# Row gathers spread beside the scatters, and four buffers for tile results, in a mixture-of-experts stage

### Which function is being tuned?

```python
# x: (4, 512, 256) f32. Layer 0: two attentions and a feed-forward, then an int8-weight product;
# layer 1: cross attention, then the mixture of experts below. Each is added to x after a layernorm.
def _L1_ffn_ref(x, router_w, gate_up_w, down_w, shared_gate_w, shared_up_w, shared_down_w):
    N_EXPERTS = 16; TOP_K = 2; EXPERT_DIM = 256; SHARED_DIM = 512
    ...
    logits = jnp.einsum('btc,ec->bte', x, router_w)
    top_vals, top_idx = jax.lax.top_k(logits, TOP_K)
    gates = jax.nn.sigmoid(top_vals)
    ...
    w_full = jnp.zeros((N, E), dtype=x.dtype).at[jnp.arange(N)[:, None], sel].add(gw)
    gu = jnp.einsum('nc,ech->neh', xf, gate_up_w)
    gate, up = jnp.split(gu, 2, axis=-1)
    h = jax.nn.silu(gate) * up
    out_all = jnp.einsum('neh,ehc->nec', h, down_w)
    moe = jnp.einsum('ne,nec->nc', w_full, out_all).reshape(Bb, Tt, C)
    ...
    shared = jnp.einsum('bts,cs->btc', jax.nn.silu(sg) * su, shared_down_w)
    return moe + shared
...
x = x + _L1_ffn_ref(_layernorm(x, axis=-1), ...)
```

### What was edited?

Of 47 gathers, ten instead of 32 are issued ahead of the scatters, and one stands behind each of the scatters 0 to 36; 16 rows tiles are held instead of 32. The tile results `yt` have four buffers instead of two, with one semaphore each for the landings, and the counts that SyncE waits for are computed for four. The branch in which SyncE waits for the scatter just before, whatever the expert, now goes up to scatter 4 instead of 2. The number of gathers in flight stays eight under another name.

```diff
--- before.py
+++ after.py
@@ -1454,8 +1454,10 @@
         def sem(name):
             return phase.enter_context(nc.semaphore(name))
 
-        NX = 32
-        ROWS_SEM = 8
+        NX = 16
+        AHEAD = 10
+        IN_FLIGHT = 8
+        NY = 4
         LATE = B - EARLY_SHARED
         w_gu = sb("w_gu", [P, NE, KD, 2 * EH], F32)
         w_dn = sb("w_dn", [P, NE, EH // P, D], F32)
@@ -1486,7 +1488,7 @@
         sgt = sb("sgt", [P, 2, EH], F32)
         ht = sb("ht", [P, 2, EH], F32)
         hTt = sb("hTt", [P, 2, EH // P, P], F32)
-        yt = sb("yt", [P, 2, D], F32)
+        yt = sb("yt", [P, NY, D], F32)
         bank = [phase.enter_context(nc.psum_tensor(f"ebank{i}", [P, 512], F32)) for i in range(8)]
 
         w_in = sem("w_in")
@@ -1501,7 +1503,7 @@
         y_full = sem("y_full")
         y_read = sem("y_read")
         chain2 = sem("chain2")
-        xr_in = [sem(f"xr_in{i}") for i in range(ROWS_SEM)]
+        xr_in = [sem(f"xr_in{i}") for i in range(IN_FLIGHT)]
         xT_full = sem("xT_full")
         xT_read = sem("xT_read")
         gu_full = sem("gu_full")
@@ -1511,7 +1513,7 @@
         hT_read = sem("hT_read")
         yt_full = sem("yt_full")
         yt_read = sem("yt_read")
-        sum_out = [sem(f"sum_out{i}") for i in range(2)]
+        sum_out = [sem(f"sum_out{i}") for i in range(NY)]
         rows_out = sem("rows_out")
         landings_ready = sem("landings_ready")
         apart = sem("apart")
@@ -1535,14 +1537,14 @@
                     sp.dma_start(o[b], acc[:, b * QT:(b + 1) * QT, :]).then_inc(rows_out, 16)
                 sp.wait_ge(landings_ready, 1)
                 for s in range(1, TILES):
-                    last = sum_out[(s - 1) % 2]
-                    if s <= 2:
+                    last = sum_out[(s - 1) % NY]
+                    if s <= NY:
                         sp.wait_ge(last, 16)
                     else:
                         sp.wait_ge(last, sp.value_load(landings[0:1, s:s + 1], min_val=16, max_val=8 * TILES))
                     sp.sem_inc(apart, 1)
-                for i in range(2):
-                    sp.wait_ge(sum_out[i], 16 * ((TILES + 1 - i) // 2))
+                for i in range(NY):
+                    sp.wait_ge(sum_out[i], 16 * ((TILES + NY - 1 - i) // NY))
 
             @block.gpsimd
             def _(pool):
@@ -1551,7 +1553,7 @@
                 pool.iota(iota_p[:, :], [[0, 1]], base=0, channel_multiplier=1,
                           allow_small_or_imprecise_dtypes=True).then_inc(consts, 1)
                 pool.memset(table[:, :, :], NOWHERE).then_inc(consts, 1)
-                pool.iota(landed[0:1, 1:TILES + 2], [[16, (TILES + 1) // 2], [0, 2]], base=0, channel_multiplier=0,
+                pool.iota(landed[0:1, 1:TILES + 2], [[16, (TILES + 1) // NY], [0, NY]], base=0, channel_multiplier=0,
                           allow_small_or_imprecise_dtypes=True).then_inc(consts, 1)
                 for t in range(TT - QT, TT):
                     for k in range(2):
@@ -1566,25 +1568,27 @@
                 pool.wait_ge(token_ready, 1)
 
                 def rows(s):
-                    if s >= ROWS_SEM:
-                        pool.wait_ge(xr_in[s % ROWS_SEM], 16 * (s // ROWS_SEM))
+                    if s >= IN_FLIGHT:
+                        pool.wait_ge(xr_in[s % IN_FLIGHT], 16 * (s // IN_FLIGHT))
                     if s >= NX:
                         pool.wait_ge(xT_full, s - NX + 1)
                     pool.indirect_dma_start(xr[:, s % NX, :], None, tokens_of,
-                                            bass.IndirectOffsetOnAxis(token[:, s:s + 1], 0)).then_inc(xr_in[s % ROWS_SEM], 16)
-
-                for s in range(NX):
+                                            bass.IndirectOffsetOnAxis(token[:, s:s + 1], 0)).then_inc(xr_in[s % IN_FLIGHT], 16)
+
+                for s in range(AHEAD):
                     rows(s)
+                gathered = AHEAD
                 pool.wait_ge(rows_out, 16 * B)
                 for s in range(TILES):
                     if s:
                         pool.wait_ge(apart, s)
                     pool.wait_ge(yt_read, s + 1)
                     pool.indirect_dma_start(sums, bass.IndirectOffsetOnAxis(home[:, s:s + 1], 0),
-                                            yt[:, s % 2, :], None, bounds_check=SLOTS - 1, oob_is_err=False,
-                                            compute_op=ALU.add).then_inc(sum_out[s % 2], 16)
-                    if s % 2 == 0 and NX + s // 2 < TILES:
-                        rows(NX + s // 2)
+                                            yt[:, s % NY, :], None, bounds_check=SLOTS - 1, oob_is_err=False,
+                                            compute_op=ALU.add).then_inc(sum_out[s % NY], 16)
+                    if gathered < TILES:
+                        rows(gathered)
+                        gathered += 1
 
             @block.scalar
             def _(act):
@@ -1602,9 +1606,9 @@
                     if s >= 2:
                         n = s - 2
                         act.wait_ge(yt_full, n + 1)
-                        if n >= 2:
-                            act.wait_ge(sum_out[n % 2], 16 * (n // 2))
-                        act.activation(yt[:, n % 2, :], bank[6 + n % 2][:, 0:D], ACT.Identity,
+                        if n >= NY:
+                            act.wait_ge(sum_out[n % NY], 16 * (n // NY))
+                        act.activation(yt[:, n % NY, :], bank[6 + n % 2][:, 0:D], ACT.Identity,
                                        scale=gate[:, n:n + 1]).then_inc(yt_read, 1)
 
             @block.tensor
@@ -1646,7 +1650,7 @@
                             turn_table()
 
                 def turn_rows(s):
-                    pe.wait_ge(xr_in[s % ROWS_SEM], 16 * (s // ROWS_SEM + 1))
+                    pe.wait_ge(xr_in[s % IN_FLIGHT], 16 * (s // IN_FLIGHT + 1))
                     if s >= 2:
                         pe.wait_ge(xT_read, s - 1)
                     for k in range(KD):
```

### Where does the old version spend its time?

The page is one execution under the profiler, slowest core; times in us unless marked ns, Lnnn a source line. Parts: engine busy times, 40 slices in busy tenths (PEclk is TensorE's granted clock), DMA queues, the critical chain, the costliest instruction groups (busy, mean ns, idle before and its releaser), DMA issues. The chain is left out here.

```text
span 1387.2 us, 18252 instructions
## 1 busy us (share of the span) xinstructions
PE 1261.1 (91%) x5694; PEld 570.0 (41%) x5694; DVE 890.7 (64%) x2045; ACT 661.3 (48%) x1243; POOL 523.6 (38%) x731
## 2 busy tenths in 40 slices
PE   6899989989999999999999999998899879999996
PEld 3233432423343224454453444443242335565653
DVE  4889779788877985458557567568768423233332
ACT  2256445555645655546546556456656541012222
POOL 4444251153312411326217227225413122556654
PEclk9699999999999999999999999999999999999998
DMA  8473422424430333033123123124522005934331
GB/s 252 135 245 85 138 68 78 122 62 131 129 107 24 108 92 107 13 95 107 47 62 107 47 62 108 46 62 123 138 85 48 17 16 137 337 92 59 51 42 13
DMA packets 113216, 131.53 MB, mean 95 GB/s; under 512 B 17017, under 2 KB 93305, under 8 KB 112867
## 3 DMA queue, kind: packets, MB, share of 16 engines
q1 hardware_dynamic: 102867, 119.91, 29.8%
q0 software_dynamic: 10256, 10.45, 4.6%
HBM read 83.25 MB, written 48.40 MB: 95 GB/s over the span
## 5 line engine op out<-in xcount | busy, mean ns | idle before, releaser
L1288 DVE TENSOR_REDUCE Mx<-bank 128x1 f32<-128x512 f32 x512 | 338.8, 685 | 204.8 <-PE bank L1022 202.8
L904 ACT ACTIVATE prob<-bank 128x512 f32<-128x512 f32 x576 | 332.2, 594 | 258.0 <-PE bank L1048 256.3
L1048 PE MATMUL bank<-QS,KS 99*128 99x512 bf16 x768 | 296.0, 387 | 37.8 <-ACT prob L904 19.4
L1022 PE MATMUL bank<-KS,QS 96*128 96x512 bf16 x768 | 298.4, 390 | 12.9 <-DVE Mx L1285 6.3
L1061 PE MATMUL bank<-prob,V 128*17 128x512 f32 x1536 | 206.1, 609 | 0.7 <-ACT prob L904 0.7
L904 ACT ACTIVATE prob<-prob 128x512 f32<-128x512 f32 x192 | 120.9, 630 | 159.4 <-DVE prob L1299 158.5
L1048 PEld LDWEIGHTS bank<-QS,KS 99*128 99x128 bf16 x768 | 74.9, 98 | 233.1 <-ACT prob L904 131.4
L1022 PEld LDWEIGHTS bank<-KS,QS 96*128 96x128 bf16 x768 | 76.1, 99 | 123.4 <-issue 47.5
L1285 DVE CUSTOM_DVE_ANT_0 bank<-bank,ff_h 128x512 f32<-128x512 f32 x128 | 87.9, 696 | 21.7 <-PE bank L1022 21.1
L741 POOL TENSOR_SCALAR parts<-rest 128x512 bf16<-128x512 f32 x47 | 29.1, 620 | 186.5 <-DVE rest L1248 185.9
L1583 POOL DMA_INDIRECT out<-yt,home x47 | 73.6, 1566 | 57.0 <-SPq L1543 30.5
(11 more groups left out here) (180 smaller groups left out, 1834.6 us busy)
## 6 DMA issues: line engine op xcount, KB each, us to landing
stack_scr<-parts SPq DMA_DIRECT2D x48, 384.0 KB, 2.6
QS<-stack_scr SPq DMA_DIRECT2D x47, 384.0 KB, 4.1
KS<-stack_scr SPq DMA_DIRECT2D x47, 384.0 KB, 5.1
stack_scr<-parts SPq DMA_DIRECT2D x48, 256.0 KB, 2.9
w_gu<-in_gate_up SPq DMA_DIRECT2D x16, 512.0 KB, 10.2
stack_scr<-parts SPq DMA_DIRECT2D x48, 128.0 KB, 2.8
cT<-in_ctxT SPq DMA_DIRECT2D x8, 512.0 KB, 5.9
w_dn<-in_down SPq DMA_DIRECT2D x16, 256.0 KB, 10.0
```

The source lines that it names most:

```text
L904: act.activation(prob[:, u % NP_, j, :], src, ACT.Exp, scale=CAST).then_inc(exp_done, 1)
L1022: pe.matmul(m, QS[0:STACK, h, qt * P:(qt + 1) * P], KS[0:STACK, h, :], start=True, stop=True).then_inc(s_full, 1)
L1048: pe.matmul(bankT[e % NT][:, :], KS[0:ROWS, h, kt * P:(kt + 1) * P], QS[0:ROWS, h, :], start=not on_pe, stop=True).then_inc(t_full, 1)
L1288: dve.tensor_reduce(dst, b, AX.X, ALU.max).then_inc(s_read, 1)
```

### How fast was the old version?

| | us |
|---|---|
| median of 3 runs | 1386.48 |
| lowest, highest | 1383.58, 1391.49 |
| the profiled execution, its own time | 1388.96 |
| its span in the trace | 1387.2 |
| TensorE busy, share of the span | 1261.1, 91% |
| GpSimd busy, share of the span | 523.6, 38% |
| GpSimd issuing scatters, line 1583, 47 times | 73.6 |
| GpSimd issuing gathers, line 1573, 47 times | 45.4 |
| ScalarE idle before line 1607, for the landing of a scatter | 92.6 |

### What was expected?

The prediction took GpSimd's list of scatters and gathers as the bound of the expert stage: 14, 63, 63 and 18 us make 158 against 144.5, about 14 us more, so 1400 us, between 1391 and 1406.

### Did it help?

Run time went up by 0.95%.

| | before | changed |
|---|---|---|
| median of 10 runs, us | 1385.94 | 1400.34 |
| lowest, highest | 1383.58, 1391.49 | 1397.25, 1401.35 |
| span of the profiled execution | 1387.2 | 1397.5 |
| first to last scatter start in it | 144.53 | 158.70 |

The kernel became slower: ratio 1.0095, 95% interval 1.008 to 1.0109, or 14.4 us between the medians. The two spans differ by only 10.3 us, because the stage begins earlier in the changed kernel's profiled execution: GpSimd's first instruction in it, ahead of every changed one, starts at 1157.86 instead of 1160.50, and the first gather at 1187.80 instead of 1191.14. From the first scatter on, the stage is 14.2 us longer, which is what the medians show.

A forecast was written before the change was run, and what follows sets the result against it.

The forecast's parts named there:

- Who sets the end: Expert stage: GpSimd issues scatters 3.14 us each, nearly level with TensorE's 3.02 us a tile; the end follows the last scatter.
- The price of a gather: GpSimd's list: a scatter without a gather behind it holds it 1.85 us; a gather adds 1.31, together 3.17 us.
- The sum: Expert stage from the first scatter at 1235.04: four terms giving 158 us against 144.5, about 14 us more.
- Three scatters at the head that wait for the one before: Start of the scatters: three wait for the landing before them, the third newly so, 14 us.
- Fourteen later ones: Scatters from the fourth on that wait for a landing at a change of expert: 14 at 4.5, 63 us.
- Twenty ordinary ones with a gather: Scatters with a gather and no landing wait: 20 at 3.17, 63 us.
- The last nine: End of the expert stage: nine scatters without gathers, 18 us by a pace of 2.0.
- The room ahead of the first scatter: GpSimd before the first scatter: it still waits for its tile, so the room made there is worth nothing.
- The ten ahead suffice: Gathers issued ahead of the scatters: ten are enough; no size given.
- The other side: Expert stage: gathers mostly hide in landing waits, scatters follow TensorE, 139 instead of 144.5 us, kernel 1381 us; faster 0.07.

### Why was the prediction right?

The main cause: GpSimd sets the pace of the expert stage, and the change moved 22 gathers from a stretch where it had nothing else to do to places between scatters. Each takes 1.3 us there. Fourteen more of them than before stand ahead of a scatter that waits for no landing, 14 x 1.31 = 18 us. With the four result buffers kept and the gathers put back (31 ahead, 16 beside) the kernel took 1381.23 us instead of 1400.34, and the twenty pitches at those places 45.73 us instead of 63.99. With two result buffers as before and only the gathers moved it took 1402.56 us. The net loss is 14.4 us and not 18 because the four buffers take 5.1 us off the last nine scatters and the longer branch adds 1.5 us at scatter 3.

- **Who sets the end.** The prediction took GpSimd's list, though the page of the profile shows it at 38% busy and TensorE at 91%. That held: in the changed kernel the last ten scatters stand 1.86 to 1.88 us apart with only 0.30 us of issue between them, and TensorE waits 13.4 us in the stage, where it waited 3.7 us before. Even in a stretch of 52 us of that stage TensorE is busy for 45.00 us and GpSimd for 35.00, because neither the 0.30 us between two issues nor the wait for a landing counts as busy. The Trainium skill (Perfetto Trace Analysis, Identifying the Most-Contended Engine) takes the engine with the highest occupancy as the bottleneck, but judges TensorE by its weight loads and its arithmetic rate and not by how busy its matmuls look. In that stretch the weight loads are busy for 23.70 us, less than GpSimd's 35.00, so there the trace agrees; over the whole execution busy shares don't point at GpSimd (weight loads 41%, VectorE 64%, GpSimd 38%). What the same page says under Optimization Strategy, to look for the gaps of an engine and for what ends them, is the reading that worked.
- **The price of a gather.** 3.17 us a pitch with a gather and 1.85 without were read from the kernel before. Measured after: 3.17 to 3.19 in 19 of 20 such pitches (the other 3.61), 1.86 to 1.88 at the end. Taking away the last six gathers between scatters shortened the pitches that wait for nothing by 3.9 us, three times 1.31, and the median by 3.4 us, not by six times 1.31: the other three gathers lay inside landing waits, and without them no pitch there became shorter by more than 0.2 us (one grew by 0.95).
- **The sum.** Three scatters at the head that wait for the one before: forecast 14 us, measured 14.02. Fourteen later ones: forecast 63, measured 63.91. Twenty ordinary ones with a gather: forecast 63, measured 63.99. The last nine: forecast 18, measured 16.78; this term was too long, since a pace of 2.0 us was assumed where four buffers let them come at 1.86. In all 158 forecast, 158.70 measured; that it is so close is partly luck, as the terms miss by up to 1.2 us in both directions.
- **The room ahead of the first scatter.** It was called worthless, since that scatter waits for its tile. That held: GpSimd sat idle 31.53 us before it.
- **"The ten ahead suffice".** The step that ten gathers ahead keep TensorE supplied was wrong as it stood. TensorE waited 14 times, 13.4 us in all, for gathered rows, a wait that the kernel before doesn't have. It cost nothing only because GpSimd was behind anyway: with 16 gathers ahead, so that rows came six scatters earlier, and six gathers that nobody reads put in the place of those taken from between the scatters, the kernel took 1400.12 us, and TensorE waited 14.4 us for hidden rows instead.
- **The other side.** The strongest way to a gain was put at 1381 us: gathers hidden, scatters following TensorE at 3.02 us a tile, 139 us. With the gathers put back and four buffers, the run came to 1381.23 us and 140.70 us from the first scatter to the last, and TensorE was busy for 51.62 us of a stretch of 52 us. So that was the worth of the four buffers without the gathers' new place: 5.6 us off the 1386.8 of before. The two timelines show 3.8 us of it: the last nine scatters take 16.72 us instead of 21.91, the twenty others 0.8 us less, and the seventeen at landings, scatter 3 among them, 2.2 us more. The gathers' new place costs 19 us, over three times as much.

What stays open: why the part ahead of the expert stage was some 3 us shorter in the changed kernel's profiled execution. Most of it (2.64 us) lies ahead of the first changed instruction, and the medians don't show it. Also open is why the pitch of scatter 35, at a landing, is 3.84 to 3.96 us with gathers around it and 4.72 to 4.93 without.

### What carries over to other kernels?

When one engine issues both the loads and the stores of a pipeline, ask of each issue what else the engine had to do at that place. In this kernel an issue in a stretch with nothing to do, or inside a wait, was free; between two that were ready it cost its full time plus the gap, 1.3 us. Spreading loads evenly "one beside each store" takes them out of the free places, and the busy share of the engine, 38% before and after, shows nothing of it: write down the pitches by what ends each.

### What did the runs show of the hardware?

An indirect DMA of 128 rows of 1 KB held GpSimd for 1.55 to 1.64 us as an adding scatter and for 0.94 to 1.01 us as a gather, each with 0.30 us of issue before the next; the times stayed within these bounds in all six kernels. From its start a scatter landed after 3.8 us in the median (2.7 to 4.3 in the changed kernel), and a next scatter that waited for it started 4.4 to 4.7 us after it as a rule (3.96 to 5.11 in the changed kernel).

The Trainium skill (DMA: Bandwidth & Descriptors, Anatomy of one DMA) puts a DMA that GpSimd issues at about 2.0 us plus the bytes over 436 GB/s; for the 131 kB of a scatter that makes an estimate of 2.3 us. The scatters here, which add and whose 3.8 us include some 1.6 us of issuing, took longer, and the traces' figure is the one to plan with.
